# Eight-stage network on one core: late parameters and wide weights issued inside stages, folding pieces dealt anew, the mapped-block selection made in the mixture stage

## The chip, the cores and the metric

The kernel runs on one core of one Trainium2 chip. The metric is the device time in microseconds of one execution. TensorE (PE) multiplies matrices into PSUM, VectorE (DVE) and ScalarE (ACT) work on SBUF and PSUM, GpSimd (POOL) on SBUF, and SyncE (SP) issues the DMAs. Each engine takes its instructions in order; they meet through semaphores.

## The reference, cut to what matters

The network has four layers, each an attention and a feed-forward part, and after each part `x = layernorm(x + part(x))`. The input is 16 sequences of 256 tokens with 128 features, 4096 tokens in all, in float32. The change touches these parts:

```python
# layer 1, feed-forward: mixture of 8 experts, the two best for each token
scores = x @ gate_w.T;  topk -> softmax of the two -> total_probs
h1, h2 = x @ w12[e].T (halves of 256);  y = sum_e probs_e * (silu(h1) * h2) @ w3[e].T

# layer 2, attention over mapped blocks (M = 256 tokens, blocks of 64, nb = 4)
mrm = mapping[0..M].reshape(nb, 64);  seg_idx = mrm // 32
key_pos = seg_idx * 32 + [0, 4, ..., 28];  mask_k = key_pos < M
idx0 = where(mask_k[:, 0], mapping[clip(key_pos[:, 0], 0, M - 1)], 0)
K, V at idx0, times the mask;  Q at mrm;  softmax(Q K^T * scale) V -> projection

# layer 2, feed-forward: butterfly transforms of 9 stages around a gelu
h = x @ W_exp + b_exp;  h = butterfly(h, up);  h = gelu(h + up_bias)
h = butterfly(h, down);  y = h @ W_con + b_con + down_bias
```

## The kernel before, in words

The program is a chain of eight stages (`phases` 0 to 7 in `build`) behind a `setup`: 0 attention with relative positions, 1 mixture of 4 experts, 2 attention in a band, 3 mixture of 8 experts, 4 attention over mapped blocks (`hilbert_attention`), 5 butterfly feed-forward, 6 attention by hashed buckets, 7 ternary feed-forward. All tokens stay in SBUF. Every stage loops over `groups` = 8 groups of 512 tokens (4 tiles of 128). Each stage is a block with one instruction list for each engine, and a block ends for all engines together; `end_phase` then clears the stage's semaphores and has an empty block of its own (L63). The order of the work is written out by hand: the list of each engine in a stage is the order in which it runs.

**Loads.** `setup` (L85 to L140) issues on SP, in this order, four loads of x, ten loads of the parameters of stage 0 (`early`, L93), and 29 loads of all other parameters (`late`, L95); then SP waits for the early ones. Meanwhile PE transposes x and DVE and ACT copy it out. Three stages have wide weights (`WIDE`: stages 1, 3 and 7) that share one buffer. They are loaded by `load_wide` (L2719), a block of its own ahead of stage 0 (three loads), of stage 2 (three) and of stage 4 (five), in which only SP has work. SP waits for the late parameters within stage 0 (L601).

**The mixture stage** (`moe`, L143). For each group there are 16 steps, called f. PE's list in a step (L280 to L299): six matmuls of 512 columns for the two halves (`up`, L254 to L256, high and low parts), at f = 6 the transposes of the group before (`turn`, L275, which wait for its normalisation), at f = 8 the router of the next group, then four matmul pairs of `down` for the step before (L265). ACT makes the silu (L322), DVE multiplies (L427). DVE also adds an expert's output (L379) at every odd step, makes the sums for the normalisation of the group before at f = 2 (L388, L391), normalises it at f = 4 (`norm`, L398, four operations of 128x128 from SBUF to SBUF), splits the next group's x at f = 6, and compares, ranks and makes gates for the next group at f = 10, 12 and 14.

**POOL in stage 3.** `norm_root` (L217, L219) makes the reciprocal root that `norm` waits for, `gate_powers` (L211) the exponentials of the router. Between them POOL folds the butterfly of stage 5 into its matrices (`ButterflyWeights`): for each of 9 stages n, `matrices(n)` has eight products (L2081), a wait, and four additions (L2089); `rows(n)` has four products on one partition (L2061), a wait, and two additions (L2065). SP loads the weights of piece n when pieces up to n - 2 are done (`load`). In the loop over groups POOL's order was: `norm_root(g - 1)`, `rows(g)`, `gate_powers(g + 1)`, `matrices(g + 1)`; then, after the loop, `rows(8)`, `norm_root(7)` and `finish` (L2094).

**Stage 4's start.** Before its first group the stage makes the selection from the mapping (L2528 to L2567 on DVE, L2357 to L2363 on PE, three iotas on POOL), in a chain that goes DVE, PE, DVE, PE, DVE; PE, ACT and POOL wait for its end (`pre`, 3). Then `select(0)` (L2377) starts.

Of the kernel before, what the change touches and what calls it, by code (L numbers as in the profile page):

```python
# [6 lines left out]
ALU = mybir.AluOpType  # L7
# [7 lines left out]
P = 128  # L15
# [53 lines left out]
def setup(core, D, params):  # L69
# [4 lines left out]
    with ExitStack() as ctx:  # L74
# [8 lines left out]
        late = [p for p in params if not p[1].startswith("l0_")]  # L83
        core.params_count = 16 * len(late)
        with nc.Block() as block:  # L85
            @block.sync
            def _(sp):
# [6 lines left out]
                for tile, name in late:  # L94
                    sp.dma_start(tile, D[name]).then_inc(core.params_in, 16)  # L95
# [47 lines left out]
def moe(core, name, w1, w3, w2, router, router_bias, experts, folded=None):  # L143
# [10 lines left out]
    with ExitStack() as ctx:  # L154
# [34 lines left out]
        if folded is not None:  # L189
            folded.open(ctx)  # L190

        with nc.Block() as block:
# [6 lines left out]
            def _(pool):  # L199
# [34 lines left out]
                if folded is not None:  # L234
                    folded.rows(pool, groups)
                norm_root(groups - 1)
                if folded is not None:
                    folded.finish(pool)

            @block.tensor  # L240
            def _(pe):
# [39 lines left out]
                for k in range(TOTAL):  # L281
# [48 lines left out]
            def _(dve):  # L330
# [90 lines left out]
                for k in range(TOTAL):  # L421
# [20 lines left out]
                    if f == 14 and g + 1 < groups:  # L442
                        make_gates(g + 1)
                add_expert(groups - 1, E - 1)
# [26 lines left out]
def flow_attention(core, name, kind, wq, wk, wv, wo, bq, bk, bv, bo, relk=None, relv=None):  # L471
# [58 lines left out]
    with ExitStack() as ctx:  # L530
# [66 lines left out]
        with nc.Block() as block:  # L597
            @block.sync
            def _(sp):
                if rel:  # L600
                    sp.wait_ge(core.params_in, core.params_count)  # L601
# [1403 lines left out]
class ButterflyWeights:  # L2005
# [85 lines left out]

    def finish(self, pool):
# [155 lines left out]
def hilbert_attention(core, name, w):  # L2248
# [15 lines left out]
    with ExitStack() as ctx:  # L2264
# [12 lines left out]
        dve_step, pre, pre_pe, counted = sem("dve_step"), sem("pre"), sem("pre_pe"), sem("counted")  # L2277
        mapc = sb("mapc", [P, 2])
        mapr = sb("mapr", [1, SEQ])
        map_cols = sb("map_cols", [P, 2, P])  # L2280
        pos = sb("pos", [P, 2])
        offs = sb("offs", [P, NB, S])
        thr = sb("thr", [P, SEQ // SEG + 1])
        over = sb("over", [P, NB, SEQ // SEG + 1])
        seg = sb("seg", [P, NB])
        inside = sb("inside", [P, NB])
        kp = sb("kp", [P, NB, S])
        at = sb("at", [P, 2, NB * S])
        idx = sb("idx", [P, SEQ + NB * S])
        wrap = sb("wrap", [P, SEQ + NB * S])  # L2290
        sel = sb("sel", [P, 2, SEQ + NB * S])
        khead = sb("khead", [P, NB, H])
        vhead = sb("vhead", [P, NB, P])
        vbias = sb("vbias", [P, NB, P])
        valid = sb("valid", [P, SEQ])
        invalid = sb("invalid", [1, SEQ])
        scaled = sb("scaled", [P, SEQ])
        row = sb("row", [1, GT])
        ob = sb("ob", [P, P])
# [17 lines left out]
        with nc.Block() as block:  # L2317
            @block.gpsimd
            def _(pool):
                pool.iota(pos[:], pattern=[[P, 2]], base=0, channel_multiplier=1, allow_small_or_imprecise_dtypes=True)  # L2320
                pool.iota(offs[:], pattern=[[0, NB], [DIL, S]], base=0, channel_multiplier=0,
                          allow_small_or_imprecise_dtypes=True)
                pool.iota(thr[:], pattern=[[SEG, SEQ // SEG + 1]], base=0, channel_multiplier=0,
# [494 lines left out]
```

## Time and profile before

| | us |
|---|---|
| median of 3 runs (lowest, highest) | 2375.91 (2372.58, 2380.99) |
| the profiled execution's own time | 2375.37 |
| its span in the trace | 2373.6 |

| engine | busy us | share | instructions |
|---|---|---|---|
| PE | 2061.2 | 87% | 20550 |
| DVE | 1429.3 | 60% | 3461 |
| ACT | 815.3 | 34% | 1312 |
| POOL | 730.0 | 31% | 939 |

| stage | first work of the stage, us |
|---|---|
| 0 | 26.3 |
| 1 | 427.3 |
| 2 | 746.7 |
| 3 | 1089.0 |
| 4 | 1420.1 |
| 5 | 1553.8 |

Busy time is what an engine spent in instructions; waits, semaphores and the issuing of DMAs are not in it. The granted clock of TensorE is given as a share of full speed, 1.00 or 0.50 (2.4 or 1.2 GHz), and 0.921 is its mean over this execution. Times in the trace count from the start of the span.

### The profile page before, as it was taken

To read this page: it belongs to the slowest core of one execution; us is meant where nothing else is said; L and a number is where in the kernel's file an instruction comes from. 1 tells how busy PE (TensorE), PEld (TensorE's weight loads), DVE (VectorE), ACT (ScalarE), POOL (GpSimd) and SP (SyncE) were. 2 spreads that over 40 slices of the span, in tenths; PEclk is the share of its full clock that TensorE was granted. 3 is DMA by queue.
4 is the path that set the end of the run, shared out by engine and by line. 5 is a ranking of instruction groups with operands and counts; after the bars stand their busy time and mean duration, and the time that the engine had idled before them with its cause. 6 is when DMAs were issued, how large, how long until landed. Compare 5 with 4: busy or idle time off the path is not lost. (4 is left out here: it accounts for less than half of the span.)

```text
span 2373.6 us, 50075 instructions
## 1 busy us (share of the span) xinstructions
PE 2061.2 (87%) x20550; PEld 1642.7 (69%) x20550; DVE 1429.3 (60%) x3461; ACT 815.3 (34%) x1312; POOL 730.0 (31%) x939
## 2 busy tenths in 40 slices
PE   5888887899997999997999968887788887679998
PEld 3656665788885777776888866765566665448887
DVE  4556654555555445445777766736999999543443
ACT  1333333322221333333222212232344444355553
POOL 1444445101111222215655543322444444200000
PEclk7999989899998999997999988887799998879999
DMA  3000000000001000001011000000000000000000
GB/s 118 2 2 2 2 2 2 1 1 1 1 1 54 2 2 2 2 2 54 19 36 35 20 31 19 1 1 1 1 2 2 2 2 2 2 1 5 10 10 14
DMA packets 16994, 27.71 MB, mean 12 GB/s; under 512 B 3057, under 2 KB 12796, under 8 KB 15743
## 3 DMA queue, kind: packets, MB, share of 16 engines
q1 hardware_dynamic: 16766, 24.51, 3.2%
q8 instruction: 164, 2.69, 0.5%
q14 instruction: 64, 0.52, 0.1%
HBM read 22.41 MB, written 2.10 MB: 10 GB/s over the span
## 5 line engine op out<-in xcount | busy, mean ns | idle before, releaser
L1038 DVE TENSOR_REDUCE a_smax<-bank 128x2 f32<-128x320 f32 (+2 forms) x512 | 232.4, 517 | 188.8 <-PE bank L776 188.7
L427 DVE TENSOR_TENSOR m_hid<-m_silu,bank 128x512 f32<-128x512 f32 x256 | 175.7, 687 | 225.6 <-PE bank L256 167.0
L322 ACT ACTIVATE m_silu<-bank 128x512 f32<-128x512 f32 x256 | 153.1, 598 | 446.7 <-PE bank L256 446.7
L265 PEld LDWEIGHTS bank<-wide,m_hid 128*128 128x128 f32 x2048 | 268.0, 193 | 25.7 <-DVE m_hid L427 6.9
L265 PE MATMUL bank<-wide,m_hid 128*128 128x128 f32 x2048 | 273.5, 277 | 5.6 <-DVE m_hid L427 5.6
L935 ACT ACTIVATE a_prob<-bank 128x768 f32<-128x768 f32 (+1 forms) x256 | 179.8, 754 | 273.2 <-PE bank L811 273.1
L254 PE MATMUL bank<-m_x_hi,m_w_hi 128*128 128x512 f32 x512 | 225.9, 441 | 1.1 <-DVE m_w_lo L409 1.1
L256 PE MATMUL bank<-m_x_hi,m_w_lo 128*128 128x512 f32 x512 | 204.1, 399 | 0.0
L255 PE MATMUL bank<-m_x_lo,m_w_hi 128*128 128x512 f32 x512 | 202.6, 396 | 0.0
L1261 POOL TENSOR_TENSOR a_corner<-a_corner,a_csum 128x1024 f32<-128x1024 f32 x64 | 123.6, 1932 | 235.3 <-DVE a_csum L1670 235.3
L805 PE MATMUL bank<-a_qf,a_kz 32*128 32x160 f32 (+2 forms) x2048 | 130.7, 344 | 34.0 <-DVE a_smax L1038 28.6
L211 POOL TENSOR_TENSOR m_lexp<-m_base_e,m_lsub 128x16 f32<-128x16 f32 (+1 forms) x16 | 67.3, 4209 | 224.3 <-DVE m_lsub L346 224.3
L805 PEld LDWEIGHTS bank<-a_qf,a_kz 32*128 32x128 f32 x2048 | 86.1, 188 | 57.3 <-issue 48.7
L756 PE MATMUL bank<-a_masks,identb 128*128 128x160 bf16 x1024 | 106.3, 235 | 18.7 <-ACT a_prob L935 9.6
L776 PE MATMUL bank<-a_kz,a_qf 32*128 32x160 f32 (+2 forms) x2048 | 120.0, 351 | 0.0
L256 PEld LDWEIGHTS bank<-m_x_hi,m_w_lo 128*128 128x128 f32 x512 | 97.7, 191 | 23.0
L830 PE MATMUL bank<-a_prob,a_vpad 128*32 128x160 f32 (+2 forms) x2048 | 107.2, 329 | 3.1 <-POOL a_prob L666 3.1
L664 POOL TENSOR_SCALAR_AFFINE_SELECT a_prob<-a_prob 128x260 f32<-128x260 f32 x128 | 53.3, 416 | 181.4 <-ACT a_prob L935 181.4
L254 PEld LDWEIGHTS bank<-m_x_hi,m_w_hi 128*128 128x128 f32 x512 | 98.8, 193 | 12.9 <-DVE m_w_lo L409 1.3
L255 PEld LDWEIGHTS bank<-m_x_lo,m_w_hi 128*128 128x128 f32 x512 | 98.9, 193 | 11.9
L756 PEld LDWEIGHTS bank<-a_masks,identb 128*128 128x128 bf16 x1024 | 70.0, 98 | 51.4 <-issue 17.9
L1534 ACT ACTIVATE a_corner<-a_corner 128x1024 f32<-128x1024 f32 x64 | 67.7, 1057 | 105.4 <-DVE a_corner L1661 104.6
(402 smaller groups left out, 4401.4 us busy)
## 6 DMA issues: line engine op xcount, KB each, us to landing
wide<-in_m_w SPq DMA_DIRECT2D x6, 1024.0 KB, 6.8
fold_wst<-in_f_up SPq DMA_DIRECT2D x9, 512.0 KB, 4.0
fold_wst<-in_f_down SPq DMA_DIRECT2D x9, 512.0 KB, 4.9
x_tok<-in_x SPq DMA_DIRECT2D x4, 512.0 KB, 6.1
wide<-in_f_h SPq DMA_DIRECT2D x2, 1024.0 KB, 7.5
out<-x_tok SPq DMA_DIRECT2D x8, 256.0 KB, 2.3
wide<-in_f_w SPq DMA_DIRECT2D x3, 256.0 KB, 2.9
w_l_wqkv<-in_l_wqkv SPq DMA_DIRECT2D x2, 192.0 KB
```

Source lines behind the costliest of these rows:

```text
L254: pe.matmul(to, hi, x_hi[:, u], start=True, stop=False)
L255: pe.matmul(to, hi, x_lo[:, u], start=False, stop=False)
L256: pe.matmul(to, lo, x_hi[:, u], start=False, stop=True).then_inc((up1_done, up3_done)[which], 1)
L265: last = pe.matmul(bank[:, DOWN + nth % 2, t * P:(t + 1) * P], hid[:, k % 2, t * P:(t + 1) * P], w2[:, f, :], start=(f % FT == 0 and t == ...
L322: act.activation(silu[:, k % 2, :], bank[:, UP1 + k % 2, :], ACT.Silu).then_inc(silu_done, 1)
L427: dve.tensor_tensor(hid[:, k % 2, :], silu[:, k % 2, :], bank[:, UP3 + k % 2, :], ALU.mult).then_inc(hid_done, 1)
L756: pe.matmul(bank[:, b, c + m0:c + m0 + mask.shape[1]], core.identb[:], mask, start=(r == 0), stop=False, skip_group_check=True)
L776: last = pe.matmul(bank[:, b, c:c + width], qf[row:row + 32, g % 2, s * SEQ + tile * P:s * SEQ + (tile + 1) * P], kz[row:row + 32, g % 2, ...
L805: pe.matmul(bank[:, b, c:c + width], kz[row:row + 32, g % 2, h % 4, s * SEQ + tile * P:s * SEQ + (tile + 1) * P], qf[row:row + 32, g % 2, ...
L935: act.activation(prob[:, place_of(n, pair), :, 0:nk], bank[:, b:b + 2, 0:nk], ACT.Exp).then_inc(expd, 1)
L1038: last = dve.tensor_reduce(smax[:, s, qt, h:h + 5:4], bank[:, b:b + 2, c:c + keys], AX_X, ALU.max)
L1261: pool.tensor_tensor(tile, tile, csum[:, unit % 2].unsqueeze(2).to_broadcast([P, 64, 16]), ALU.mult).then_inc(weighted, 1)
```

## The change

1. `setup` issues only x and the early parameters. The 29 late loads and the three wide loads of stage 1 are issued by SP within stage 0, where SP then waits for the late parameters.
2. The blocks of `load_wide` are gone. Stage 2's SP issues the wide loads of stage 3, stage 4's SP those of stage 7.
3. The folding is dealt anew by `piece(at)`, with two places a group: 2g right behind `norm_root(g - 1)`, and 2g + 1 behind `gate_powers(g + 1)`. Of three places in turn the first gets `matrices` of an even n, the second two `rows`, the third `matrices` of the odd n. So place by place: m0, r0 r1 | m1, m2 | r2 r3, m3 | m4, r4 r5 | m5, m6 | r6 r7, m7 | m8, r8 and `finish` | nothing (a bar between groups 0 to 7).
4. The selection of stage 4 is made in stage 3 by `BlockMap`: three iotas on POOL behind `gate_powers(0)`, and in the last group DVE's `columns` (f = 3), `segments` (6), `positions` (8), `heads` (10) and `selection` (13), and PE's `spread` (behind `up` at f = 4) and `pick` (f = 11), in the router's PSUM bank. Stage 4 starts with `select(0)` at once.

```diff
@@ setup
         early = [p for p in params if p[1].startswith("l0_")]
-        late = [p for p in params if not p[1].startswith("l0_")]
...
                 for tile, name in early:
                     sp.dma_start(tile, D[name]).then_inc(first_in, 16)
-                for tile, name in late:
-                    sp.dma_start(tile, D[name]).then_inc(core.params_in, 16)
                 sp.wait_ge(first_in, 16 * len(early))
@@ moe, gpsimd
                 gate_powers(0)
                 if folded is not None:
+                    block_map.count(pool)
                     folded.begin(pool)
-                    folded.matrices(pool, 0)
                 for g in range(groups):
                     if g:
                         norm_root(g - 1)
                     if folded is not None:
-                        folded.rows(pool, g)
+                        folded.piece(pool, 2 * g)
                     if g + 1 < groups:
                         gate_powers(g + 1)
                     if folded is not None:
-                        folded.matrices(pool, g + 1)
-                if folded is not None:
-                    folded.rows(pool, groups)
+                        folded.piece(pool, 2 * g + 1)
+                    if folded is not None and g == groups - 2:
+                        folded.finish(pool)
                 norm_root(groups - 1)
-                if folded is not None:
-                    folded.finish(pool)
@@ moe, tensor
+                    if block_map is not None and g == groups - 1 and f == 4:
+                        pe.wait_ge(ranked, groups)
+                        block_map.spread(pe, bank[:, LOGITS, :])
+                    if block_map is not None and g == groups - 1 and f == 11:
+                        block_map.pick(pe, bank[:, LOGITS, :])
                     if k:
                         down(k - 1)
@@ moe, vector, at the end of a step of the last group
+                        if f == 3:
+                            block_map.columns(dve)
...
+                        if f == 13:
+                            block_map.selection(dve, bank[:, LOGITS, :])
@@ ButterflyWeights
+    def piece(self, pool, at):
+        n = 2 * (at // 3)
+        if at % 3 == 0 and n < self.STAGES:
+            self.matrices(pool, n)
+        if at % 3 == 1:
+            for m in range(n, min(n + 2, self.STAGES)):
+                self.rows(pool, m)
+        if at % 3 == 2 and n + 1 < self.STAGES:
+            self.matrices(pool, n + 1)
@@ BlockMap (new), the parts on PE
+    def spread(self, pe, rows):
+        pe.wait_ge(self.columns_made, 1)
+        ones = self.core.ones_row
+        pe.matmul(rows[:, 0:SEQ], ones[:], self.mapr[:], start=True, stop=True, skip_group_check=True)
+        pe.matmul(rows[:, SEQ:SEQ + P], ones[:], self.w["l2_bo"][:], start=False, stop=True, skip_group_check=True)
+        pe.matmul(rows[:, SEQ + P:SEQ + 2 * P], ones[:], self.w["l2_bv"][:], start=False, stop=True,
+                  skip_group_check=True).then_inc(self.rows_spread, 1)
...
+    def pick(self, pe, rows):
+        pe.wait_ge(self.at_made, 1)
+        pe.wait_ge(self.bank_read, 1)
+        for t in range(2):
+            last = pe.matmul(rows[:, 0:self.NB * self.S], self.map_cols[:, t, :], self.at[:, t, :], start=(t == 0), stop=(t == 1))
@@ hilbert_attention: the same chain leaves the start of the stage
-                pe.wait_ge(pre, 1)
-                pe.matmul(bank[:, 0, 0:SEQ], core.ones_row[:], mapr[:], start=True, stop=True)
...
-                dve.wait_ge(pre, 3)
+            @block.sync
+            def _(sp):
+                loads(sp)
@@ build
+            def issue(sp):
+                if with_params:
+                    for tile, name in late:
+                        sp.dma_start(tile, D[name]).then_inc(core.params_in, 16)
+                for view, name in views:
+                    sp.dma_start(view, D[name]).then_inc(core.ffn_in, 16)
+                if with_params:
+                    sp.wait_ge(core.params_in, 16 * len(late))
+            return issue
```

## Rows read from the trace of the kernel before

**Rows 1.** The page's part on busy time: engine, us, share, instructions.
```profile
PE 2061.2 (87%) x20550; PEld 1642.7 (69%) x20550; DVE 1429.3 (60%) x3461; ACT 815.3 (34%) x1312; POOL 730.0 (31%) x939
```

**Rows 2.** The timeline of the first 27 us: start, us, engine line operation, count.
```profile
10.03 0.28 SPq L93 DMA_DIRECT2D w_l_relv<-in_l_relv  x1
...
11.59 0.59 ACT L127 COPY x_pad<-bank 128x512 f32<-128x512 f32 x1 [0.82 <-PE bank L138]
...
23.37 0.29 SPq L95 DMA_DIRECT2D w_f_w3s<-in_f_w3s  x1
...
26.34 0.23 DVE L981 TENSOR_SCALAR a_wqs<-w_l_wq 128x128 f32<-128x128 f32 x1 [14.49 <-PEq L2719]
```

**Rows 3.** Windows at the start: busy us per engine, PE's granted clock, DMA.
```profile
15.00:16.00 1.00, 0.00 (x0) 0.00 (x0) 0.00 (x0) 0.00 (x0) 0.00 (x0) 0.67 0.63 178
```

**Rows 4.** The page's DMA issues: count, KB each, median us to landing.
```profile
x_tok<-in_x SPq DMA_DIRECT2D x4, 512.0 KB, 6.1
out<-x_tok SPq DMA_DIRECT2D x8, 256.0 KB, 2.3
```

**Rows 5.** The timeline between stages 0 and 1, then stages 1 and 2.
```profile
425.73 0.59 ACT L954 COPY x_pad<-bank 128x512 f32<-128x512 f32 x1 [7.99 <-PE bank L867]
427.25 0.11 POOL L200 MEMSET m_base_e<- 128x16 f32 x1 [3.95 <-POOLq L63]
...
743.59 0.59 ACT L309 COPY x_pad<-bank 128x512 f32<-128x512 f32 x1 [8.33 <-PE bank L275]
...
746.70 0.12 POOL L612 MEMSET a_pad_score<- 128x32 f32 x1 [5.54 <-SPq L597]
```

**Rows 6.** The timeline from the end of stage 3 to select(0).
```profile
1412.65 1.25 POOL L2094 TENSOR_TENSOR fold_row<-fold_row,w_f_upb 1x512 f32<-1x512 f32 x1
1412.79 1.98 DVE L398 TENSOR_SCALAR x_tok<-m_acc,meanvar,rstd 128x128 f32<-128x128 f32 x4 [1.48 <-POOL rstd L219]
...
1415.97 0.59 ACT L309 COPY x_pad<-bank 128x512 f32<-128x512 f32 x1 [9.20 <-PE bank L275]
...
1420.11 0.28 DVE L2528 CAST a_mapr<-w_l_mapr 1x256 f32<-1x256 int32 x1 [5.35 <-PEq L2719]
...
1421.28 1.22 PE L2357 MATMUL bank<-a_mapr,ones_row 1*128 1x256 f32 x2 [5.35 <-DVE a_map_cols L2532]
...
1426.46 1.06 PE L2363 MATMUL bank<-a_at,a_map_cols 128*128 128x32 f32 x4 [3.10 <-DVE a_at L2553]
...
1430.73 4.21 PE L2377 MATMUL bank<-a_sel,x_tok 128*128 128x288 f32 x8 [3.21 <-DVE a_vbias L2567]
```

**Rows 7.** POOL's timeline in group 7 of stage 3.
```profile
1371.25 1.02 POOL L219 TENSOR_TENSOR rstd<-var_eps,minus_half 128x4 f32<-128x4 f32 x1
...
1376.98 6.90 POOL L2081 TENSOR_TENSOR fold_tmp<-fold_wst,fold_both 128x256 f32<-128x256 f32 x8
1383.96 2.79 POOL L2089 TENSOR_TENSOR fold_both<-fold_tmp 128x256 f32<-128x256 f32 x4
```

**Rows 8.** DVE in groups 0, 6, 7; last, line L398 in 1376 to 1380.
```profile
1133.91 0.94 DVE L365 TENSOR_TENSOR m_chosen<-m_chosen,m_lexp 128x32 f32<-128x32 f32 x1
...
1336.35 2.92 DVE L398 TENSOR_SCALAR x_tok<-m_acc,meanvar,rstd 128x128 f32<-128x128 f32 x4
...
1374.17 9.80 DVE L398 TENSOR_SCALAR x_tok<-m_acc,meanvar,rstd 128x128 f32<-128x128 f32 x4
...
L398 DVE TENSOR_SCALAR x_tok<-m_acc,meanvar,rstd x1: 7518/7518/7518, 1375.5 to 1375.5; 128x128 f32<-128x128 f32 x1
```

**Rows 9.** PE's timeline in group 6, then group 7.
```profile
1342.78 1.05 PE L265 MATMUL bank<-wide,m_hid 128*128 128x128 f32 x8
...
1384.03 1.11 PE L275 MATMUL bank<-ident,x_tok 128*128 128x128 f32 x4 [5.99 <-DVE x_tok L398]
...
1388.43 1.05 PE L265 MATMUL bank<-wide,m_hid 128*128 128x128 f32 x8
```

**Rows 10.** A window of group 7: busy us per engine, then PE's granted clock.
```profile
1387.00:1388.00 1.00, 1.00 (x5) 0.73 (x4) 0.00 (x0) 0.06 (x1) 1.00 (x2) 0.75 0.00 0
```

More of the change, by code:

```diff
@@ L190, in moe @@
             folded.open(ctx)
+            block_map.open(ctx)
         with nc.Block() as block:
@@ L468, in link, with flow_attention @@
         self.eng.wait_ge(self.sem, self.n)
-def flow_attention(core, name, kind, wq, wk, wv, wo, bq, bk, bv, bo, relk=None, relv=None):
+def flow_attention(core, name, kind, wq, wk, wv, wo, bq, bk, bv, bo, loads, relk=None, relv=None):
     nc, bank, groups = core.nc, core.bank, core.groups
@@ L2257, in hilbert_attention @@
+def hilbert_attention(core, name, w, block_map, loads):
     nc, bank, groups = core.nc, core.bank, core.groups
@@ L2276, in hilbert_attention @@
         turned, turned_out = sem("turned"), sem("turned_out")
[L2277 to L2299, printed above, removed]
+        dve_step = sem("dve_step")
+        sel, khead, vhead, vbias = block_map.sel, block_map.khead, block_map.vhead, block_map.vbias
+        invalid, scaled, ob = block_map.invalid, block_map.scaled, block_map.ob
         xq = sb("xq", [P, GT])
@@ L2355, in _ @@
             def _(pe):
-                pe.wait_ge(pre, 1)
-                pe.matmul(bank[:, 0, 0:SEQ], core.ones_row[:], mapr[:], start=True, stop=True)
-                pe.matmul(bank[:, 3, 0:P], core.ones_row[:], w["l2_bo"][:], start=True, stop=True)
-                pe.matmul(bank[:, 1, 0:P], core.ones_row[:], w["l2_bv"][:], start=True, stop=True).then_inc(pre_pe, 1)
-                pe.wait_ge(pre, 2)
-                for t in range(2):
-                    last = pe.matmul(bank[:, 2, 0:NB * S], map_cols[:, t, :], at[:, t, :], start=(t == 0), stop=(t == 1))
-                last.then_inc(pre_pe, 1)
-                pe.wait_ge(pre, 3)
                 def select(g):
@@ L2549, in _ @@
-                step.link(dve.tensor_scalar(seg[:], seg[:], float(SEG), -float(SEG), ALU.mult, ALU.add))
-                step.link(dve.tensor_tensor(kp[:], offs[:], seg[:].unsqueeze(2).to_broadcast([P, NB, S]), ALU.add))
-                step.link(dve.tensor_scalar(kp[:], kp[:], 0.0, float(SEQ - 1), ALU.max, ALU.min))
-                for t in range(2):
-                    last = dve.tensor_scalar(at[:, t, :], kp[:].rearrange("p b s -> p (b s)"), pos[:, t:t + 1], None, ALU.is_equal)
-                last.then_inc(pre, 1)
@@ L2711, in build, with wide_views @@
         wide = core.sbuf(ctx, "wide", [P, max(sum(size(n) for n in names) for names in WIDE.values())])
[L2712 removed]
         setup(core, D, params)
         core.end_phase()
[L2716 to L2729 removed]
+        def wide_views(phase):
+            at, views = 0, []
+            for name in WIDE[phase]:
+                view = wide[:, at:at + size(name)]
+                if len(D[name].shape) == 3:
+                    view = view.rearrange("p (a b) -> p a b", b=int(D[name].shape[2]))
+                w[name] = view
+                views.append((view, name))
+                at += size(name)
+            return views
@@ new lines, in build, with loads_of @@
+        late = [p for p in params if not p[1].startswith("l0_")]
+        arrived = {}
+        def loads_of(phase, with_params):
+            views = wide_views(phase)
+            arrived[phase] = 16 * (sum(len(WIDE[p]) for p in arrived) + len(views))
+            def issue(sp):
[7 more added lines that the diff above has]
+            return issue
```

174 lines of the change are left out of this document (103 added, 71 removed).

## The prediction

> **What bounds the kernel now.** The page's busy row first: the reader is to see PE busy 87% of the span and no other engine over 60% [rows 1]. So the time is PE's, and what an edit is worth is what it does to the stretches in which PE stands still. Then the timelines of those stretches. At the start PE's and the copying engines' last work ends at 12.2 us (ACT's copy, 11.59 + 0.59), yet stage 0 begins at 26.34, because SP issues the parameter loads until 23.66 [rows 2]. Between stage 3 and stage 4, ACT's last copy ends at 1416.56 and PE's first selection matmul starts at 1430.73 [rows 6]. In the last group of stage 3 PE waits 5.99 us for one normalisation [rows 9]. The change touches all three.
>
> **The start.** What removes SP's queue from the path: of SP's list only the ten early parameters stay ahead of the wait. The last of them is issued at 10.03 [rows 2]. A load into a quiet queue lands 2.3 us after its issue, the four big x loads take 6.1 [rows 4]. I take 2.3, since the x loads are nearly over by then: 12.33, just behind ACT's 12.18. From the end of SP's last issue (23.66) to stage 0's first work is 2.68 us; in it stands the block of the wide load. What such a block costs shows between stages 1 and 2: from ACT's end (744.18) to the next stage's first work is 2.52 us with it, between stages 0 and 1 (426.32 to 427.25) 0.93 without [rows 5], so 1.59. Hence stage 0 begins at 12.33 + 2.68 - 1.59 = 13.42 instead of 26.34: **-12.9 us**. Bounds: -13.1 (ACT's end decides) and -9.1 (the last parameter takes 6.1 us). The 29 late and three wide loads now run beside stage 0; nothing before stage 1 reads them, SP has no other work there, and stage 1 begins only at 427.25 [rows 5]. If that cover failed it would be the transfers' few us again. The clock: it fell to half within 15 to 16 us, some 4 us after PE's last work, which ACT's copy at 11.59 took over [rows 2, 3], and stage 0 began on it. Now PE resumes some 2 us after that work. I give nothing for that: stage 0 opens with DVE work at 26.34 on which PE's first matmuls depend, and PE can idle and lose the clock again there. Between -2 and +1.
>
> **The wide load ahead of stage 2:** its block goes: **-1.6 us** [rows 5]. The three issues move onto SP, idle in stage 2.
>
> **The entry of stage 4.** The load's block goes, and the whole chain DVE, PE, DVE, PE, DVE that made the selection, 1420.11 to 1430.73. With 0.93 us for the plain change of stage, select(0) starts at 1416.56 + 0.93 = 1417.49 instead of 1430.73: **-13.2 us** [rows 5, 6]. PE starts at the low clock in both cases. What is late next is PE itself, with select(0). The bounds are -13.2 and -11.6 (should the new DMA issues weigh like the old block).
>
> **The end of stage 3.** The last addition of the folding (1412.65, 1.25 us on POOL) ran beside the last normalisation, four VectorE scalar operations that took 1.98 us [rows 6]. They began 0.14 us behind the addition and can have been held by it 1.1 us at most. I take **-0.9 us** (0 to -1.1).
>
> **The folding in the last group.** Before, POOL ran, right behind rstd of group 6 (1371.25 + 1.02 = 1372.27, call it R), the rows of piece 7 and then at once the matrices of piece 8. The normalisation started at R + 1.90 and took 9.80 us; one of its four operations took 7518 ns [rows 7, 8]. PE wanted its result at 1384.03 - 5.99 = R + 5.77. In an ordinary group the normalisation (1336.35) takes 2.92 us and the matmuls that follow two steps on start 6.43 us behind its start; here 14.26 us behind (1388.43 - 1374.17). So the stall is worth 7.83 us, of which 5.99 is idle and 1.84 half-speed work: the clock is 0.75 in 1387 to 1388, back only then [rows 8 to 10]. In the new order group 7 has no folding: **-7.8 us**.
>
> **What the new order of the pieces adds.** This is where I expect the gain to leak. piece(2g) runs right behind norm_root(g-1), the same place. In group 0 there is no normalisation to delay, in groups 2 and 5 it is rows, in group 7 nothing; it is *matrices* in groups 1, 3, 4 and 6 (pieces 1, 4, 5 and 8). Before, this place held rows only, four operations and a wait, two operations and a wait. Now eight products start at R and last 6.90, then four additions of 2.79 in all [rows 7], and the normalisation arrives at R + 1.90 in the middle of the products. How long is it held? The 7518 ns operation began at 1375.5, ahead of the products, and ended at 1383.0, 0.9 us (one product) before they did: it let seven of the eight pass and came in ahead of the last [rows 7, 8]. Where rows ran, four operations took 2.92 us, 0.73 each; a burst there is four operations or two. So I read it as: it gets in only where POOL has at most one more operation before its next wait. Then the first operation ends near R + 6.1, the second behind the products (R + 7.0), the third ahead of the last addition (R + 9.1), the fourth behind it, R + 6.90 + 0.08 + 2.79 + 0.1 = R + 9.9. PE wants it at R + 5.77: 4.1 us idle. Then the clock: PE idle 5.99 us lost it 1.84 us; at 4.1 us I take 1.5 (0 to 1.84). That is 5.6 us in each of four groups: **+22.4 us**. Bounds for the four: 0, if they are held as by rows (2.92, [rows 8]), and 31.3, if each costs the 7.83 seen.
>
> The Trainium skill (SBUF — State Buffer, section Who interferes with whom) says of this pair that whoever issues first holds the shared ports "for the whole instruction", that is for one. By that rule the hold would be one product, some 0.9 us, and the sum would lose these 22.4 us; the 7518 ns row spans seven products and more and speaks against it [rows 8].
>
> Nothing else waits for the pieces: gate powers are asked for at step 10 and the normalisation stands at step 4, so matrices that end at R + 9.8 leave POOL free by then even if R came late; each piece's weights are issued more than one slot ahead. The three counting operations lie in the first group behind the gate powers, on a POOL that then has its folding's start to do and nobody waiting; on the path they would be under 1 us.
>
> **The selection in the last group.** PE is the bound there, so its new work counts whole: the three spreads (1.22 for 256 columns, two of half the width, 2.4 in all) and the pick (1.06) at half clock [rows 6]; at full clock 1.2 and 0.5. DVE's first chain (columns) took 1.17 us from 1420.11 to PE's start and stands just ahead of the spread: part of it is slack of the step, I take a wait of 0.8 (0 to 1.2). The other four DVE chains share the 9.5 us from 1421.28 to 1430.73 with PE's two parts, some 2 us each, and lie in steps in which group 7 has no split, ranking or gates to do: nothing. **+2.5 us**; bounds 1.7, and 10.6 if the whole chain 1420.11 to 1430.73 were exposed.
>
> **Sum** against the profiled execution (2375.37 us, 1.8 of it around the span of 2373.6; 0.5 under the median 2375.91): -12.9 - 1.6 - 13.2 - 0.9 - 7.8 + 22.4 + 2.5 = -11.5, so 2363.9, said as 2364.
>
> **Rivals.**
> A. The normalisation slips in between products one by one. For it: the operations held by rows took 0.73 us each, and an operation with two inputs that met the products in their middle, in group 0 at 1133.91, took 0.94 [rows 8]. Against: the 7518 ns one, the only one of its kind that met products. Then only 4 x 0 of hold: 2375.4 - 33.9 = 2341.5. The rule of the Trainium skill above would give this time too.
> B. Slower. The held normalisations cost more than all the rest saves: the gains without them are 33.9 us, so it decides from 8.5 us for each of the four groups. That needs the clock to stay at half for some 9 us of matmuls each time rather than the 3.5 us after 1384.03. At 10 us each: 2381.5. Against it: the 7.83 of the worst case seen.
> C. The selection isn't hidden but only moved: PE waits through its DVE chain in group 7, +10.6 instead of +2.5: 2372. For it: PE stands in order behind the spread and the pick. Against: the two are seven steps apart, and POOL is idle.
>
> **Chances.** Forecast 0.68 (its own range 2357 to 2371: hold 3.5 to 7.5 us a group, the start's -9.1), A 0.18, B 0.06, C 0.08. The range that leaves out at most 2 in 10 takes in A: 2340 to 2371. What can be told from no change is 0.3%, 7.1 us, so 2368.8 to 2383. Faster: 0.59 of the forecast, 0.18 of A, 0.01 of C, 0.78; same 0.08 and 0.07, 0.15; slower 0.07.
>
> **What would show it.** Stage 0's first DVE work near 13.4 us; 0.93 us between stages 1 and 2; select(0) within 1 us of ACT's last copy in stage 3. In stage 3 the normalisation at 8 us (from R + 1.9 to R + 9.9) in groups 1, 3, 4 and 6 with a PE wait of about 4 us each, and at 1.1 in group 7; if it is under 3.5 in all, A is right. A PE wait over 2 us at the spread or the pick would show C. The forecast is wrong as a whole if the four waits are missing or are over 8 us.

## The result and the profile after

| | before | after |
|---|---|---|
| median of 4 runs each (lowest, highest), us | 2378.38 (2372.58, 2380.99) | 2342.74 (2337.07, 2346.53) |
| profiled execution, us (span) | 2375.37 (2373.6) | 2342.27 (2340.5) |

The ratio is 0.9849, 95% interval 0.9823 to 0.9874: 35.6 us less. The forecast was 11.5 us less, 2364; the time stands where rival A stood (2341.5). The range held it, the forecast's mechanism did not.

The page's busy row after. PE has the same 20550 instructions and 7.1 us less busy time than in [rows 1]; the other 26 of the span's 33.1 us were idle time of PE.

```profile
PE 2054.1 (88%) x20550; PEld 1634.5 (70%) x20550; DVE 1419.3 (61%) x3461; ACT 814.7 (35%) x1312; POOL 732.8 (31%) x939
```

The stages, each measured from the end of the semaphore clearing (L63) ahead of it to the next, so a load block counts to the stage that it stands ahead of:

| stage | setup | 0 | 1 | 2 | 3 | 4 | 5 | 6 | 7 |
|---|---|---|---|---|---|---|---|---|---|
| before, us | 24.6 | 402.6 | 317.8 | 344.0 | 328.4 | 136.4 | 72.1 | 483.9 | 263.8 |
| after, us | 13.1 | 404.0 | 316.6 | 342.3 | 322.6 | 120.9 | 71.4 | 485.7 | 263.9 |

Timeline after, at the start, at group 1 and the last group of stage 3, and at the entry of stage 4: start, us, engine line operation, count, idle before. L991 is the line that was L981; L2091, L216, L270 and L2480 are the products, `norm_root`, `turn` and `select`.

```profile
9.99 0.28 SPq L91 DMA_DIRECT2D w_l_relv<-in_l_relv  x1
11.84 0.58 ACT L123 COPY x_pad<-bank 128x512 f32<-128x512 f32 x1 [0.92 <-PE bank L134]
13.16 0.35 SPq L2797 DMA_DIRECT2D w_m_r<-in_m_r  x1
13.20 0.23 DVE L991 TENSOR_SCALAR a_wqs<-w_l_wq 128x128 f32<-128x128 f32 x1 [1.11 <-PEq L63]
...
1131.73 1.01 POOL L216 TENSOR_TENSOR rstd<-var_eps,minus_half 128x4 f32<-128x4 f32 x1
1132.72 7.12 POOL L2091 TENSOR_TENSOR fold_tmp<-fold_wst,fold_both 128x256 f32<-128x256 f32 x8
1134.65 3.63 DVE L398 TENSOR_SCALAR x_tok<-m_acc,meanvar,rstd 128x128 f32<-128x128 f32 x4
1138.36 0.65 PE L270 MATMUL bank<-ident,x_tok 128*128 128x128 f32 x4
...
1361.39 0.67 PE L2327 MATMUL bank<-map_mapr,ones_row 1*128 1x256 f32 x2 [0.67 <-DVE map_map_cols L2322]
1361.75 1.11 DVE L398 TENSOR_SCALAR x_tok<-m_acc,meanvar,rstd 128x128 f32<-128x128 f32 x4
...
1394.84 1.12 DVE L398 TENSOR_SCALAR x_tok<-m_acc,meanvar,rstd 128x128 f32<-128x128 f32 x4 [1.47 <-POOL rstd L216]
1397.16 0.58 ACT L309 COPY x_pad<-bank 128x512 f32<-128x512 f32 x1 [8.34 <-PE bank L270]
1398.71 1.30 PE L2480 MATMUL bank<-map_sel,x_tok 128*128 128x288 f32 x2 [1.59 <-PEq L63]
```

Read from top to bottom: SP's late loads no longer stand ahead of stage 0 (13.20 for 26.34 in [rows 2]). In group 1 the normalisation starts in the middle of the eight products, R + 1.9 as forecast, but takes 3.63 us, not 8, and PE follows at once. Group 7's takes 1.11 for the 9.80 of [rows 8]. PE stands 0.67 us at the spread. Select(0) starts 0.97 us behind ACT's last copy.

The four normalisations one by one: line 398 in group 1: count, shortest, median and longest in ns.

```profile
L398 DVE TENSOR_SCALAR x_tok<-m_acc,meanvar,rstd x4: 885/966/1051, 1134.7 to 1137.4; 128x128 f32<-128x128 f32 x4
```

Each operation came in at the next boundary between two products. Then the waits of PE in stage 3 after, groups 1 to 7 and the tail (line waited at, us in total, times, longest): no `turn` waits in any of the seven groups. The 5.1 is the last `turn`, behind group 7, and the 1.6 is the change of stage.

```profile
PE bank L270 <- DVE x_tok L398: 5.1, 1, 5.1
PE bank L2480 <- PEq L63: 1.6, 1, 1.6
PE bank L2327 <- DVE map_map_cols L2322: 0.7, 1, 0.7
```

That leaves a puzzle. If products let VectorE in at every boundary, why did one operation wait 7518 ns in [rows 8]? The experiments are mostly about that. An operation of VectorE that waits so long is called held here, and such a stretch a hold. Two theories stood first: **chain** (products that follow straight on row products and row additions hold VectorE, always) and **chance** (one unlucky moment in the profiled execution).

### The profile page after: what moved, and what is told of

Same layout as the page of the kernel before. It is cut to its first block and busy times, and to the rows that moved or that the text cites. A ratio compares the mean times of both kernels' runs of the same rounds, so it can differ in the third digit from the quotient of the medians.

```text
span 2340.5 us, 50041 instructions
## 1 busy us (share of the span) xinstructions
PE 2054.1 (88%) x20550; PEld 1634.5 (70%) x20550; DVE 1419.3 (61%) x3461; ACT 814.7 (35%) x1312; POOL 732.8 (31%) x939
## 5 line engine op out<-in xcount | busy, mean ns | idle before, releaser
L1271 POOL TENSOR_TENSOR a_corner<-a_corner,a_csum 128x1024 f32<-128x1024 f32 x64 | 123.6, 1932 | 234.2 <-DVE a_csum L1680 234.2
```

What stands on the lines that cost most here:

```text
L1271: pool.tensor_tensor(tile, tile, csum[:, unit % 2].unsqueeze(2).to_broadcast([P, 64, 16]), ALU.mult).then_inc(weighted, 1)
```

## The experiments

Each run was timed beside the kernel before (h1 and h2 with two executions, the others with four to eight), whose medians were 2376.1 to 2379.5. A difference between two runs that were not timed together is uncertain by some 4 us or more, as the intervals of the ratios show; where it matters the length of the stage in the traces is given beside it.

### The order of rows and matrices

Every group gets the order that group 7 alone had:

```diff
@@ the kernel before, moe, gpsimd, in the loop over groups
                         folded.rows(pool, g)
+                        folded.matrices(pool, g + 1)
                     if g + 1 < groups:
                         gate_powers(g + 1)
-                    if folded is not None:
-                        folded.matrices(pool, g + 1)
```

> The kernel before, with one change of order on POOL in stage 3: in every group rows(g) and matrices(g + 1) stand right behind norm_root(g - 1), and gate_powers(g + 1) comes after them. So each of groups 1 to 7 has the row of POOL work that group 7 alone has in the kernel before. Theory 'chain' (products that follow straight on row products and additions hold the normalisation for nearly all their length): the normalisation takes about 9.8 us in seven groups instead of one, each of the six new ones costs about the 7.8 us of group 7: 2378 + 47 = 2425 us. Theory 'chance' (the 7.5 us operation was the phase of one moment, when an operation of VectorE started in an 80 ns gap of POOL): 3 to 3.6 us in most groups and no wait for it, 2370 to 2382 us. A mixture (some groups held, others not) between them, and then the trace shows which.

Measured: 2429.8 us, ratio 1.0216 (1.0202 to 1.0230), 50 us slower. Group 2 of it, the timeline of POOL, VectorE and PE, and behind it line 397 (`norm`) in that group:

```profile
1198.13 1.01 POOL L219 TENSOR_TENSOR rstd<-var_eps,minus_half 128x4 f32<-128x4 f32 x1
1199.10 3.35 POOL L2060 TENSOR_TENSOR fold_rtmp<-fold_wst,fold_row 1x256 f32<-1x256 f32 x4
1202.53 1.41 POOL L2064 TENSOR_TENSOR fold_row<-fold_rtmp 1x256 f32<-1x256 f32 x2
1203.90 6.46 POOL L2080 TENSOR_TENSOR fold_tmp<-fold_wst,fold_both 128x256 f32<-128x256 f32 x8
...
1201.05 9.40 DVE L397 TENSOR_SCALAR x_tok<-m_acc,meanvar,rstd 128x128 f32<-128x128 f32 x4
...
1210.50 1.11 PE L274 MATMUL bank<-ident,x_tok 128*128 128x128 f32 x4 [5.59 <-DVE x_tok L397]
```

```profile
L397 DVE TENSOR_SCALAR x_tok<-m_acc,meanvar,rstd x4: 657/896/7187, 1201.0 to 1209.6; 128x128 f32<-128x128 f32 x4
```

One operation of four took 7187 ns, and so in all seven groups (7067 to 7524), each time ending as the eighth product began. Chance is out.

An eighth hold stands in group 0, and it is of another operation: the split of the next group's x, a `TENSOR_TENSOR` with two inputs from SBUF. It asked during the row additions, and PE then waited 3.11 us for VectorE's next work:

```profile
1117.43 7.11 DVE L334 TENSOR_TENSOR m_x_lo<-x_pad,m_x_hi 128x512 fp32r<-128x512 f32 x1
1117.78 7.46 POOL L2080 TENSOR_TENSOR fold_tmp<-fold_wst,fold_both 128x256 f32<-128x256 f32 x8
```

The same split was held in group 0 of g2, g3, g4 and h1 too, for 6.98 to 8.16 us. So it is not only the normalisation's operation that is held.

The same operations as in e1, products first:

```diff
-                        folded.rows(pool, g)
                         folded.matrices(pool, g + 1)
+                        folded.rows(pool, g)
```

> The kernel before, with matrices(g + 1) first and rows(g) behind it, both right behind norm_root(g - 1), gate_powers(g + 1) last. The same operations of POOL as in e1_rows_then_matrices, in the order in which the normalisation meets the products in their middle in groups 1 to 7. Theory 'chain': 3 to 3.6 us for each normalisation as in the kernel after, no wait, and the hold of group 7 gone: 2378 - 8 = 2370 us. The prediction's reading (a normalisation gets in only where POOL has at most one operation left before its next wait): about 8 us each, 5.6 us of cost in seven groups less the 7.8 of group 7, 2378 + 31 = 2409 us.

Measured: 2370.3 us, ratio 0.9963 (0.9949 to 0.9976). In group 7, where the products were met in their middle:

```profile
1374.10 3.34 DVE L397 TENSOR_SCALAR x_tok<-m_acc,meanvar,rstd 128x128 f32<-128x128 f32 x4
```

So the prediction's reading (2409 us here) falls by 39 us. The whole difference to e1 is 59.5 us; in the traces 4.6 of it lie ahead of the first normalisation, with the hold of group 0, and the seven groups with a held normalisation are 7.1 to 8.5 us longer each, 7.9 in the mean. That is the 7.8 that group 7 cost before.

### The new deal alone, and the old deal in the new kernel

`piece` and the early `finish` put into the kernel before, and nothing else:

> The kernel before with only the pieces of the folding dealt as in the kernel after (loads, blocks and selection as before). If the hold of group 7 stood in every execution: -7.8 and -0.9 us, 2378.4 - 8.7 = 2369.7 us. If it was chance of the profiled execution: -0.9, about 2377.5 us. The prediction's term of 22.4 us for the new places would make it 2392 us.

Measured: 2369.0 us, ratio 0.9954 (0.9941 to 0.9968), 10.5 us faster, where 8.7 was forecast; stage 3 is 7.7 us shorter in the trace (328.4 to 320.7). The term of 22.4 us is not there.

The kernel after with the old order of the folding:

> The kernel after with only the folding in its old order: rows(g) behind norm_root(g - 1), matrices(g + 1) behind gate_powers(g + 1), rows(8) and finish at the end. Theory 'chain': the hold of about 9.8 us is back in group 7 and costs 7.8, the last addition 0.9: 2342.7 + 8.7 = 2351.4 us; more if the operations of the selection on VectorE in that group are held as well. Theory 'chance': 2342.7 to 2344 us and a normalisation of about 3 us in group 7.

Measured: 2348.4 us, ratio 0.9886 (0.9869 to 0.9904), 5.7 us above the kernel after; stage 3 is 7.9 us longer. POOL in group 7, then PE's two waits there:

```profile
1356.73 3.35 POOL L2074 TENSOR_TENSOR fold_rtmp<-fold_wst,fold_row 1x256 f32<-1x256 f32 x4
1360.16 1.54 POOL L2078 TENSOR_TENSOR fold_row<-fold_rtmp 1x256 f32<-1x256 f32 x2
1361.67 7.21 POOL L2094 TENSOR_TENSOR fold_tmp<-fold_wst,fold_both 128x256 f32<-128x256 f32 x8
...
1360.58 0.67 PE L2330 MATMUL bank<-map_mapr,ones_row 1*128 1x256 f32 x2 [2.62 <-DVE map_map_cols L2325]
1370.50 0.66 PE L273 MATMUL bank<-ident,x_tok 128*128 128x128 f32 x4 [2.47 <-DVE x_tok L401]
```

The held operation is back (7101 ns). The row work also holds the operations of `columns`, so part of the stall has moved to the spread; 2.62 and 2.47 together are less than the 5.99 of [rows 9].

### What makes the hold: the wait, or the partitions

Two runs from e1_rows_then_matrices. The first adds a wait:

```diff
                         folded.rows(pool, g)
+                        pool.wait_ge(folded.row_done, g + 1)
                         folded.matrices(pool, g + 1)
```

> e1_rows_then_matrices (seven held normalisations, 2430 us) with one more wait on POOL between the rows and the matrices: it waits until the last row addition is done (about 0.1 us). Theory 'unbroken run': what holds VectorE is a run of POOL operations that no wait for POOL's own result breaks, and the operation that asks during the last row additions meets a run of two additions and eight products without a break. Then the wait lets it in: normalisations of about 3 to 3.6 us, no hold in group 7 either, 2371 us. Rival 'rows before products' (the change from operations on one partition to those on 128 does it, wait or no wait): the 7 us operations stay and the time stays at 2430 us.

Measured: 2371.8 us, ratio 0.9972 (0.9962 to 0.9983). All holds are gone. The second leaves the order and adds no wait, but makes the row operations on 128 partitions:

```diff
-        self.row = sb("row", [1, 2, self.WIDTH])
+        self.row = sb("row", [P, 2, self.WIDTH])
...
-        m = self.wst[0:1, n % 2, 0].rearrange("p (b s i j) -> p b s i j", s=s, i=2, j=2)
+        m = self.wst[:, n % 2, 0].rearrange("p (b s i j) -> p b s i j", s=s, i=2, j=2)
```

> e1_rows_then_matrices with the row operations made on 128 partitions instead of one (same widths, so about the same durations; partitions 1 to 127 hold unused values; no wait added). Theory 'unbroken run': the hold stays, 2430 us. Rival 'one partition': an operation of VectorE that asks while POOL works on one partition misses its turn when POOL goes on with all 128; with all operations on 128 the normalisation gets in at every boundary, 3 to 3.6 us, 2371 us.

Measured: 2369.3 us, ratio 0.9965 (0.9952 to 0.9979). POOL and `norm` in its group 7:

```profile
1376.54 3.31 POOL L2063 TENSOR_TENSOR fold_rtmp<-fold_wst,fold_row 128x256 f32<-128x256 f32 x4
1379.93 1.42 POOL L2067 TENSOR_TENSOR fold_row<-fold_rtmp 128x256 f32<-128x256 f32 x2
...
1378.48 2.95 DVE L397 TENSOR_SCALAR x_tok<-m_acc,meanvar,rstd 128x128 f32<-128x128 f32 x4
```

POOL's durations are those of the rows on one partition, and nothing is held. So "unbroken run" misses here by 61 us; it takes both, work on fewer partitions and no wait behind it. In this run and in f1 the normalisation was over as the products began: it got in between the row operations. How few partitions it takes: the same with 16 and with 64.

> e1_rows_then_matrices with the row operations on 16 partitions (one partition gave seven holds and 2430 us, 128 gave none and 2369 us). If any set smaller than the following one does it: about 7.2 us holds and 2430 us. If one partition alone does it: 3 to 3.6 us and 2370 us.

Measured: 2432.7 us, ratio 1.0228 (1.0211 to 1.0245).

> The same with the row operations on 64 partitions. If any set smaller than the following one does it: about 7.2 us holds and 2430 us. If the set must be small: 3 to 3.6 us and 2370 us; a hold of another length would show that it depends on the share of partitions that is left idle.

Measured: 2432.0 us, ratio 1.0222 (1.0204 to 1.0241). Both have seven holds of 7.05 to 7.53 us. Half of the partitions is as bad as one.

### When it begins and when it ends

The row products moved ahead of `norm_root`, so that the normalisation asks within the first wide product:

```diff
+                    if folded is not None:
+                        folded.rows(pool, g)
                     if g:
                         norm_root(g - 1)
                     if folded is not None:
-                        folded.rows(pool, g)
+                        folded.row_sums(pool, g)
                         folded.matrices(pool, g + 1)
```

> e1_rows_then_matrices with the four row products moved ahead of norm_root(g - 1), where POOL is idle; behind it stand the two row additions (1.4 us, one partition) and the eight products (128 partitions), no wait between. The normalisation starts 1.9 us behind rstd, so now it asks within the first product and not during the additions. Theory 'asked during': only an operation that asks while POOL works on one partition is held; 3 to 3.6 us each, 2371 us. Theory 'run that began on one partition': POOL's products are out of step once they follow one-partition work without a wait, whoever asks later; held until the eighth product, about 8 us in all, PE waits some 4 us, 5.6 us in each of seven groups: about 2410 us.

Measured: 2420.5 us, ratio 1.0178 (1.0163 to 1.0193). "Asked during" (2371) is out. Group 2, POOL and VectorE:

```profile
1196.59 1.43 POOL L2072 TENSOR_TENSOR fold_row<-fold_rtmp 1x256 f32<-1x256 f32 x2
1197.98 6.54 POOL L2088 TENSOR_TENSOR fold_tmp<-fold_wst,fold_both 128x256 f32<-128x256 f32 x8
...
1198.53 7.55 DVE L400 TENSOR_SCALAR x_tok<-m_acc,meanvar,rstd 128x128 f32<-128x128 f32 x4
```

```profile
L400 DVE TENSOR_SCALAR x_tok<-m_acc,meanvar,rstd x4: 758/878/5272, 1198.5 to 1205.3; 128x128 f32<-128x128 f32 x4
```

The hold is as forecast (5.3 us, until the eighth product). The time is 50.2 us above e2_matrices_then_rows where about 39 was forecast; in the traces a held group is 6.3 us longer in the mean (forecast 5.6), and the rest is mostly the hold of group 0, which was not forecast.

A wait behind the fourth of the eight products:

```diff
-        last.then_inc(self.products, 1)
-        pool.wait_ge(self.products, n + 1)
+            last.then_inc(self.products, 1)
+            pool.wait_ge(self.products, 2 * n + side + 1)
```

> e1_rows_then_matrices (seven operations held for about 7.2 us, 2430 us) with one more wait on POOL in the middle of the products: after the fourth it waits for its own result. In e1 the held operation got in ahead of the eighth product, the last before POOL's wait. Theory 'until the next wait': it now gets in ahead of the fourth: held 1.4 us of additions and three products of 0.85, about 4 us instead of 7.2, the normalisation about 6.3 us, PE's wait about 2.4 instead of 5.6 us; about 3 to 4 us a group, 2392 to 2400 us. Rival 'all products' (a wait does not end the hold once it has begun): 7 us operations and 2430 us.

Measured: 2393.2 us, ratio 1.0064 (1.0048 to 1.0080). In all seven groups the held operation (3930 to 4061 ns) ended as the fourth product began.

From these runs a picture with numbers could be made. Call an operation on fewer than 128 partitions narrow. Call the parts of POOL that it uses the late part and the rest the leading part. The leading part skips the narrow work and runs ahead by its length; VectorE gets in only where no part is inside an operation, which is called the door below. With 1.41 us of narrow work and products of 0.84 the leading part is done within the late part's seventh product, so the door opens ahead of the eighth; with a wait in the middle, ahead of the fourth. The traces do not show the parts, so this is an explanation that fits, and the two runs that tested it changed the narrow length alone:

```diff
@@ h1_one_narrow
+        pool.tensor_tensor(o[:, :, 0, :], v(0), v(1), ALU.add).then_inc(self.row_half, 1)
+        pool.wait_ge(self.row_half, n + 1)
+        pool.tensor_tensor(o[:, :, 1, :], v(2), v(3), ALU.add).then_inc(self.row_done, 1)
@@ h2_four_narrow, behind the two row additions
+        for i in range(2):
+            pool.tensor_tensor(self.spare[:, i, :], self.rtmp[:, 2 * i, :], self.rtmp[:, 2 * i + 1, :], ALU.add)
```

> e1_rows_then_matrices with a wait between the two row additions: one narrow operation (0.72 us) instead of two (1.41) runs into the products. Theory 'parts out of step': POOL's parts for the unused partitions skip a narrow operation and run ahead by its length; VectorE gets in only where all parts stand between operations, so only once the leading parts have done all products, 0.72 us before the late part ends, inside its eighth product (0.84 us). The held operation then ends behind the eighth product, not ahead of it: held about 7.3 us, the normalisation 9.6 to 9.9 us. Rival 'last before the wait' (it gets in ahead of the last operation of the run, whatever came before): it ends as the eighth product starts, about 6.6 us. The time tells little: 2425 to 2436 us.

> e1_rows_then_matrices with two more narrow additions on one partition (into a spare row, nothing reads it) between the row additions and the products, no wait: four narrow operations, 2.8 us, run into the products. Theory 'parts out of step': the leading parts end 2.8 us (3.3 products of 0.84) before the late one, inside its fifth product, so the held operation gets in ahead of the sixth: held 2.8 + 5 x 0.84 = 7.0 us, and the next operation one product later. Rival 'last before the wait': ahead of the eighth, 2.8 + 7 x 0.84 = 8.7 us. 2425 to 2432 us by the first, about 2440 us by the second.

Measured: 2433.6 us (ratio 1.0243, 1.0213 to 1.0272) and 2416.5 us (ratio 1.0171, 1.0141 to 1.0200). Group 4 of the first, the second addition and the products, then `norm`:

```profile
1297.61 0.73 POOL L2066 TENSOR_TENSOR fold_row<-fold_rtmp 1x256 f32<-1x256 f32 x1
1298.31 6.48 POOL L2081 TENSOR_TENSOR fold_tmp<-fold_wst,fold_both 128x256 f32<-128x256 f32 x8
```

```profile
L397 DVE TENSOR_SCALAR x_tok<-m_acc,meanvar,rstd x4: 637/888/7327, 1295.4 to 1297.5; 128x128 f32<-128x128 f32 x4
```

The last operation started at 1297.54 and took 7.33 us: to 1304.87, behind the end of the products at 1298.31 + 6.48 = 1304.79. Group 4 of the second:

```profile
1285.01 1.41 POOL L2068 TENSOR_TENSOR fold_spare<-fold_rtmp 1x256 f32<-1x256 f32 x2
1286.39 6.49 POOL L2083 TENSOR_TENSOR fold_tmp<-fold_wst,fold_both 128x256 f32<-128x256 f32 x8
```

```profile
L397 DVE TENSOR_SCALAR x_tok<-m_acc,meanvar,rstd x4: 630/876/6982, 1282.2 to 1290.5; 128x128 f32<-128x128 f32 x4
```

Held for 6982 ns, it ended at 1290.55, as the sixth product began (1286.39 + 5 x 0.81 = 1290.44). All held operations of `norm` in the runs:

| narrow work, no wait behind it | then products | the picture's door | seen |
|---|---|---|---|
| 0.7 us (h1) | 8 | behind the 8th | 7 of 7 |
| 1.4 us (before, e1, e4, g2, g3, g4) | 8 | ahead of the 8th | 30 of 30 |
| 1.4 us (g1) | 4, wait | ahead of the 4th | 7 of 7 |
| 2.8 us (h2) | 8 | ahead of the 6th | 3 of 7; four earlier (1st, 4th, 3rd, 3rd) |
| wait, or 128 partitions (f1, f2) | 8 | every one | nothing held |

"Last before the wait" fails in h1 and h2. The splits held in group 0 got in at the same doors, but for that of h2, which got in ahead of the last narrow addition. The four early ones of h2, and this one, are not in the picture as it stands. It may be that a boundary of the late part and one of the leading part fell together; that is only argued. In group 7 of h2 the operation behind the early one was held in its turn (3.5 us, until the seventh), so that group gained nothing. The early doors also make h2 faster (2416) than expected (2425 to 2432): the three groups with one early door are 2.3 to 5.7 us longer than in e2, the three with the sixth 7.2 to 8.4.

### The start and the selection, each undone

The kernel after with the 29 late loads back in `setup`:

> The kernel after with the 29 late loads issued in setup again (the three wide loads of stage 1 stay in stage 0, without a block of their own). By the prediction's step for the start: 12.9 us less the 1.6 of the block, stage 0's first work at 24.7 us instead of 13.2: 2342.7 + 11.5 = 2354.2 us, stage 0 itself unchanged. Rival: the loads beside stage 0 cost that stage about 3 us (its interval came out longer by that in the kernel after), so taking them away gives 3 us back: 2351 us, and stage 0 shorter by 3 us in the trace.

Measured: 2354.7 us, ratio 0.9902 (0.9886 to 0.9917), 12.0 us above the kernel after, for 11.5 expected. Stage 0's first work:

```profile
24.68 0.23 DVE L994 TENSOR_SCALAR a_wqs<-w_l_wq 128x128 f32<-128x128 f32 x1 [12.36 <-PEq L63]
```

Stage 0 took 403.6 us, with the loads beside it 404.0. In the table above it seems to have lost 1.4 us, or 3.0 with the block of 1.6 that the 402.6 holds. But it took 400.0 to 405.7 in the runs made from the kernel before, which leave it alone, and 401.2 and 401.4 in e4 and x8 with the loads beside it, so no effect of the loads on it is shown.

The kernel after with the selection in stage 4 again:

```diff
@@ hilbert_attention
+                block_map.columns(dve)
+                block_map.segments(dve, rows)
+                block_map.positions(dve, rows)
+                block_map.heads(dve, rows)
+                block_map.selection(dve, rows).then_inc(pre, 1)
```

> The kernel after with the whole selection at the start of stage 4 again (stage 3 without it, PE, ACT and POOL of stage 4 wait for its end). By the prediction's steps: the chain of 10.6 us (1420.11 to 1430.73) comes back there, 2.5 us leave stage 3: 2342.7 + 8.1 = 2350.8 us. Rival C of the prediction (the selection in stage 3 costs what it saves in stage 4): 2343 us.

Measured: 2354.4 us, ratio 0.9897 (0.9881 to 0.9912), 11.7 us above the kernel after, for 8.1 expected. The chain is as forecast:

```profile
1394.23 0.28 DVE L2300 CAST map_mapr<-w_l_mapr 1x256 f32<-1x256 int32 x1 [2.73 <-PEq L63]
...
1404.97 4.21 PE L2470 MATMUL bank<-map_sel,x_tok 128*128 128x288 f32 x8 [2.15 <-DVE map_sel L2364]
```

```profile
1404.97:1408.97 4.00, 4.00 (x8) 2.52 (x8) 0.20 (x1) 0.19 (x1) 0.00 (x0) 0.50 0.02 8
1408.97:1412.97 4.00, 3.72 (x11) 2.44 (x11) 1.80 (x3) 3.21 (x7) 1.26 (x1) 0.50 0.00 0
```

1404.97 - 1394.23 = 10.74 us, and stage 3 is 2.3 us shorter without it, which makes 8.4. The 3.3 us that are left are within what the interval of the ratio leaves open (3.7 us to either side). Part of them can be the clock. The last two rows above are windows (busy us per engine, then PE's granted clock): 0.50 for eight us behind select(0). The same two windows of the kernel after, then of the kernel before:

```profile
1398.71:1402.71 4.00, 3.90 (x8) 2.50 (x8) 0.23 (x1) 0.24 (x2) 0.01 (x1) 0.56 0.71 238
1402.71:1406.71 4.00, 3.70 (x21) 2.75 (x22) 2.10 (x4) 3.15 (x7) 1.26 (x1) 1.00 0.99 380
...
1430.73:1434.73 4.00, 4.00 (x8) 2.52 (x8) 0.00 (x0) 0.19 (x1) 0.00 (x0) 0.50 0.00 0
1434.73:1438.73 4.00, 3.63 (x22) 2.49 (x21) 1.72 (x3) 3.21 (x7) 1.27 (x1) 0.93 0.00 0
```

In the kernel after the clock was full from the second window on, though the wide loads kept the DMA engines busy beside it (share 0.71 and 0.99, the number behind the clock). The kernel before came back nearly as soon, behind the same chain as x8's. So the chain alone does not set how long the clock stays at half.

## Why the prediction was wrong, step by step

| step | forecast, us | measured |
|---|---|---|
| start | -12.9 | -13.1 (26.34 to 13.20) |
| block ahead of stage 2 | -1.6 | -1.7 (stage 2's interval, and 2.52 to 0.84 between ACT's end and its first work) |
| entry of stage 4 | -13.2 | -13.2 (14.17 between ACT's end and select(0) before, 0.97 after) |
| end of stage 3 | -0.9 | -0.9 (1.98 to 1.12) |
| stall of group 7 | -7.8 | with the line above (-8.7 forecast): -10.5 (e3) and -5.7 (e4) in the time, -7.7 and -7.9 in stage 3 |
| held normalisations, 4 groups | **+22.4** | **0** |
| selection in group 7 | +2.5 | +2.3 (stage 3, kernel after less x8) |

**The step that failed** is "it gets in only where POOL has at most one more operation before its next wait". I made it from one operation of 7518 ns, which had met products behind narrow work without a wait, and laid it on all products. It named the wrong cause, and the trace of before spoke against it: behind the gate powers an operation of VectorE met the eight products in each of groups 0 to 6, and it took 0.40 to 0.94 us each time. The row of group 0 in [rows 8] is the first of the seven:

```profile
L365 DVE TENSOR_TENSOR m_chosen<-m_chosen,m_lexp x7: 404/413/937, 1133.9 to 1360.5; 128x32 f32<-128x32 f32 x7
```

I set that row aside as of another kind, because it has two inputs; the 7.11 us of the split in e1_rows_then_matrices shows that an operation with two inputs is held as well. In the kernel after, `matrices` stands behind `rstd` (128 partitions), and each product lets one operation in; by the picture above the parts are in step there. The new deal gives `matrices` and `rows` places of their own, which removes the bad neighbourhood instead of spreading it. Without the term the sum is -33.9; measured -35.6. The four normalisations took 3.1 to 3.6 us, where 8 was forecast, and that lay within PE's slack: in group 1 it ended 0.1 us before PE used it. The difference of 1.7 us between -33.9 and -35.6 is within the interval of the result. One bound was mis-stated as well: the forecast's own range begins at 2357 with a hold of 3.5 us a group, but 3.5 us in four groups gives 2375.4 - 33.9 + 14.0 = 2355.5.

**Rival A** had the time and the mechanism for the kernel after. I gave it 0.18 since the 7518 ns spoke against it. The Trainium skill's rule (SBUF — State Buffer, section Who interferes with whom), that the holder keeps the shared ports for one whole instruction, agrees with the 0.89 to 1.05 us in group 1 of the kernel after, and not with the 7.19 us of e1_rows_then_matrices over two additions and seven products; there the measurement decides. A second rule of the Trainium skill would explain both, though not the early doors of h2_four_narrow: GPSIMD Engine Reference, section Instruction dispatch, says that each of POOL's cores serves 16 partitions of every instruction and starts the next as soon as its own share is done. That agrees with 16 and 64 partitions holding alike; the traces here do not show the cores apart.

**Rival B** needed 8.5 us for each held group. Even where rows run into matrices, in e1_rows_then_matrices, a held group cost 7.9 us in the mean, so four of them would have taken back 31.6 of the 33.9 us and no more. This deal has none.

**Rival C** is refuted by x8_selection_in_stage4: 11.7 us, not 0.

**The clock.** "PE starts at the low clock in both cases" held: in the first four us behind select(0) the granted clock was 0.50 before and 0.56 after, in the next four 0.93 and 1.00. That can give the kernel after a little, but it is not shown: with the same code for stage 4 that stage took 120.4 us in e4, 120.9 in the kernel after and 123.6 in x7.

**Chances.** 0.68 for a forecast resting on a mechanism seen once was too much.

## What to carry to other kernels

One long operation in a trace is a question, not a law: before it prices four new places, list what stood ahead of it there and does not stand ahead of them. On GpSimd, narrow operations (fewer than 128 partitions) followed without a wait by wide ones can shut VectorE's SBUF operations out until nearly the whole run is over; a wait on the narrow result (f1: 0.1 us of POOL's time) ends that, as does doing the narrow work on all partitions or putting something with a wait between. And what lies ahead of a stage's first work (load issues, small dependent chains) was worth about its full length here when it was moved to where the engine or queue had room: 12.0 us for 11.5 of load issues (x7).

## What the runs showed of the hardware

- A VectorE operation of 128x128, SBUF to SBUF, was let in at each boundary of 128-partition GpSimd operations (0.64 to 1.05 us each in the kernel after), and was held 7.05 to 7.77 us when it met 0.7 or 1.4 us of narrow work that ran into eight products. An operation with two inputs from SBUF (128x512) was held 7.11 us in the same way (e1).
- The narrow operation's own length sets where the hold ends: 0.7, 1.4 and 2.8 us of it, behind the eighth product, ahead of the eighth, ahead of the sixth at the latest (for the first operation held; with 2.8 us five of eight got in earlier).
- A GpSimd operation of 256 elements took as long on 1 partition (3.35 us for four) as on 128 (3.31).
- A wait of TensorE of 5.6 to 6.2 us made its group 7.1 to 8.5 us longer (e1): the granted clock was 0.50 for 3 to 6 us behind it.
